# A two-layer mixture-of-experts block with attention between: the second router over more attention units, and scatters released one by one

## The edit

The second layer's router steps of quads 0 to 5 are placed by a table of units, one quad every eight units, the first at units 12 to 21 and the last at units 52 to 61. Each quad gets its own reciprocal root, during the attention. The second layer's scatters go one at a time, each behind a wait on a unit's semaphore: up to four in each eight units from unit 24 on, eight more from unit 40 on; 42 of the 64 stand inside the attention's loop, and 22 behind it and behind the root of the last two quads. The first layer's scatters get such waits too: the first 32 on router steps, the other 32 on the table and on expert pairs. The projections of queries and keys move to other units; their result is copied from bank 7 to SBUF by ScalarE (`take`), and the split into parts reads the copy. Statistics are split into `stats` and `moments` one unit apart.

```diff
 
-        def router_step(s, unit_of_first):
-
-            q, odd = divmod(s - unit_of_first, 2)
-            return q if not odd and 0 <= q < MERGED else None
-
-        def read_until(s):
-
-            return sum(2 * q + first <= s for q in range(MERGED) for first in (3, 5))
+        def router_at(n, step):
+
+            q, later = divmod(n - ROUTER_UNIT[step], 2 * GRP)
+            return q if later == 0 and 0 <= q < MERGED else None
+
+        def reads_until(n):
+
+            return sum(2 * GRP * q + ROUTER_UNIT[step] <= n for q in range(MERGED) for step in ("logits", "ranks"))
 
         last_results = by_token.rearrange("p (n c) -> p n c", c=C)
 
...
@@ -525,30 +527,38 @@
                 nc.gpsimd.tensor_tensor(parts[which][:, 2, :], rest[which][:, :], parts[which][:, 1, :],
                                         ALU.subtract).then_inc(a_low[which], 1)
 
+            def root(f, group, lo, hi):
+
+                pool.wait_ge(s_veps, f * len(GROUPS) + group + 1)
+                ts = slice(lo * QUAD, hi * QUAD)
+                nc.gpsimd.tensor_tensor(rstd[:, ts], veps[:, ts], neghalf[:, ts], ALU.pow).then_inc(s_rstd, 1)
+
+            def scatter(f, those, paces=None):
+
+                for j in those:
+                    q, c = j // (QUAD * TOPK), j
+                    if j % (QUAD * TOPK) == 0:
+                        pool.wait_ge(s_pos, f * NQ + q + 1)
+                    if paces is not None:
+                        pool.wait_ge(*paces[j - those[0]])
+                    pool.indirect_dma_start(
+                        out=rows_dram, out_offset=bass.IndirectOffsetOnAxis(ap=posi[:, c:c + 1], axis=0),
+                        in_=rows_of(f, q)[:, j // TOPK % QUAD, :], in_offset=None).then_inc(s_scat[q // QSIDE], 16)
+
+            def of_quads(lo, hi):
+                return range(lo * QUAD * TOPK, hi * QUAD * TOPK)
+
             for f in range(2):
-                def root(group, lo, hi):
-
-                    pool.wait_ge(s_veps, f * len(GROUPS) + group + 1)
-                    ts = slice(lo * QUAD, hi * QUAD)
-                    nc.gpsimd.tensor_tensor(rstd[:, ts], veps[:, ts], neghalf[:, ts], ALU.pow).then_inc(s_rstd, 1)
-
-                def scatter(q):
-
-                    pool.wait_ge(s_pos, f * NQ + q + 1)
-                    for i in range(QUAD):
-                        for k in range(TOPK):
-                            c = (QUAD * q + i) * TOPK + k
-                            pool.indirect_dma_start(
-                                out=rows_dram, out_offset=bass.IndirectOffsetOnAxis(ap=posi[:, c:c + 1], axis=0),
-                                in_=rows_of(f, q)[:, i, :], in_offset=None).then_inc(s_scat[q // QSIDE], 16)
-
                 if f == 0:
                     for group, (lo, hi) in enumerate(GROUPS[:-1]):
-                        root(group, lo, hi)
-                    scatter(0)
-                    root(len(GROUPS) - 1, *GROUPS[-1])
-                    for q in range(1, NQ):
-                        scatter(q)
+                        root(0, group, lo, hi)
+                    by_router = [pace for q in range(NQ - 1)
+                                 for pace in ((s_pos, q + 1), (s_xn, min(q + 3, NQ)), (s_mask, q + 2), (s_rank, q + 2), (s_xnT, min(q + 3, NQ)))[0:4 + (q >= 3)]]
+                    scatter(0, range(0, 4), by_router[0:4])
+                    root(0, len(GROUPS) - 1, *GROUPS[-1])
+                    scatter(0, range(4, 32), by_router[4:32])
+                    by_pairs = [(s_table, 2), (s_xTp, 1), (s_gu, 1), (s_y, 1)] + [(s_y, 2 + j * 2 // 3) for j in range(28)]
+                    scatter(0, range(32, 64), by_pairs)
 
                     pool.wait_ge(s_fixed, 4)
                     nc.gpsimd.memset(vz[:, :, :], 0.0).then_inc(s_pool, 1)
@@ -566,32 +576,52 @@
                     combine(1)
                     root_of_pair(1)
                     gather_pair(2, every, [(s_y, 2 * PAIRS)] * len(every))
-                    for x in range(1, B // 2):
-                        later, latest = x + 1 < B // 2, x + 2 < B // 2
-
-                        of_units = [(a_st, 8 * (x - 1) + n) for n in (2, 3, 4, 5, 6, 6, 7, 8)]
-                        if later:
-                            weigh(x + 1)
-                        parts_of(0, x)
-                        if later:
-                            add_result(x + 1, 0)
-                        parts_of(1, x)
-                        if later:
-                            add_result(x + 1, 1)
-                        if latest:
-                            gather_pair(x + 2, every[0:2], of_units)
-                        if later:
+                    combine(2)
+                    parts_of(0, 1)
+
+                    scattered = [0]
+                    for half in range(B // 2):
+                        n = 2 * GRP * half
+                        x, y = half + 1, half + 3
+                        paces = [(a_st, n + u) for u in (1, 3, 4, 5, 6, 7, 8, 8)]
+                        between = [(a_s, n + u) for u in (7, 8, 9, 10)]
+
+                        def move(those):
+                            if y < B // 2:
+                                gather_pair(y, those, paces)
+                            elif half >= 5:
+                                scatter(1, range(scattered[0], scattered[0] + len(those)), paces[those[0]:those[0] + len(those)])
+                                scattered[0] += len(those)
+
+                        def scatter_between(i):
+                            if half >= 3 and between[i][1] <= B // 2 * 2 * GRP:
+                                scatter(1, range(scattered[0], scattered[0] + 1), between[i:i + 1])
+                                scattered[0] += 1
+
+                        move(every[0:1])
+                        if x < B // 2:
+                            parts_of(1, x)
+                        move(every[1:2])
+                        if x + 1 < B // 2:
                             root_of_pair(x + 1)
-                        if latest:
-                            gather_pair(x + 2, every[2:8], of_units)
+                        move(every[2:3])
+                        scatter_between(0)
+                        move(every[3:4])
+                        scatter_between(1)
+                        move(every[4:5])
+                        if 0 < half <= MERGED:
+                            root(1, half - 1, half - 1, half)
+                        scatter_between(2)
+                        move(every[5:6])
+                        if x + 1 < B // 2:
+                            parts_of(0, x + 1)
+                        scatter_between(3)
+                        move(every[6:8])
+                        if y < B // 2:
+                            combine(y)
                 else:
-                    for group in range(MERGED // 2):
-                        root(group, 2 * group, 2 * group + 2)
-                    for q in range(MERGED - 1):
-                        scatter(q)
-                    root(MERGED // 2, MERGED, NQ)
-                    for q in range(MERGED - 1, NQ):
-                        scatter(q)
+                    root(1, MERGED, MERGED, NQ)
+                    scatter(1, range(scattered[0], NQ * QUAD * TOPK))
 
                     for q in range(NQ):
                         if q % QSIDE == 0:
...
@@ -604,11 +634,17 @@
                 act.wait_ge(a_Tp, x + 1)
                 nc.scalar.activation(xaT[:, :], bank[at][:, :], ACT.Identity).then_inc(a_xT, 1)
 
-            def high(which, x, at=7):
+            def take(which, x, at=7):
                 act.wait_ge(a_made[which], x + 1)
 
+                beyond_first(act, a_low[which], x)
+                nc.scalar.activation(rest[which][:, :], bank[at][:, :], ACT.Identity).then_inc(a_taken[which], 1)
+
+            def high(which, x):
+                act.wait_ge(a_taken[which], x + 1)
+
                 beyond_first(act, a_spread[which], x * 48)
-                nc.scalar.activation(parts[which][:, 0, :], bank[at][:, :], ACT.Identity).then_inc(a_high[which], 1)
+                nc.scalar.activation(parts[which][:, 0, :], rest[which][:, :], ACT.Identity).then_inc(a_high[which], 1)
 
             def evac_v(x, half, at=7):
                 act.wait_ge(a_v, x + 1)
...
                 dve.wait_ge(a_comb, x + 1)
-                ch.mark(nc.vector.memset(spare[:, :], 0.0))
+                ch.mark(nc.vector.memset(spare3[:, :], 0.0))
                 for i in range(QUAD):
                     ch.mark(nc.vector.bn_stats(a_st6[:, i, :], row(x, i)))
+
+            def moments():
                 settle()
                 for i in range(QUAD):
                     ch.mark(nc.vector.bn_aggr(a_mv[:, i, :], a_st6[:, i, :]))
@@ -777,12 +821,10 @@
                     last = nc.vector.tensor_scalar(xa[:, i, 0:LAST], row(x, i)[:, 0:LAST], a_mv[:, i, 0:1], a_rs[:, i:i + 1], ALU.subtract, ALU.mult)
                 last.then_inc(a_xn, 1)
 
-            def split_rest(which, x, at=7):
```

(130 more changed lines are left out.)

6 lines of the change are left out of this document (3 added, 3 removed).

## The computation

```python
x = x + 0.5 * moe(layernorm(x))
x = x + attention(layernorm(x))      # 16 heads of 8 channels, causal
x = x + 0.5 * moe(layernorm(x))

def moe(xt):                         # 16 experts, each 128 -> 2 x 128 -> 128
    logits = xt @ Wg.T + bg
    top_vals, top_idx = top_k(logits, 2)
    rw = softmax(top_vals)           # weights of the two experts of a token
    gate, up = (xt @ Wgu[e] + bgu[e])[..., ::2], (xt @ Wgu[e] + bgu[e])[..., 1::2]
    glu = min(gate, 7) * sigmoid(1.702 * min(gate, 7))
    out_e = ((clip(up, -7, 7) + 1) * glu) @ Wd[e] + bd[e]
    return sum over the two experts of rw * out_e
```

## The kernel as it stood

| | us |
|---|---|
| median of 3 runs | 658.58 |
| the profiled execution: its own time | 662.0 |
| its span (granted clock 0.895) | 660.1 |
| busy: TensorE, VectorE, ScalarE, GpSimd | 484.8, 513.2, 312.9, 335.0 |
| attention: first and last unit's final matmul (L1292) start at | 191.4, 473.0 |
| units' final matmuls in 247.90 to 280.10 and in 408.90 to 464.00 | 8, 10 |
| second layer's scatters: first waits 15.13 for its positions, starts | 437.02 |
| first layer's scatters: first start; last of all 64 starts | 19.8; 105.0 |

### Its profile

One profiled execution on the slowest core, in us unless ns is written; L12 is line 12 of the kernel. 1 busy time (PEld: TensorE's weight loads), 2 busy tenths in 40 slices (PEclk: granted clock), 3 DMA queues, 4 the chain that ended last, 5 costly groups with the idle time before them and its releaser, 6 DMA issues.

```text
span 660.1 us, 18958 instructions
## 1 busy us (share of the span) xinstructions
PE 484.8 (73%) x6235; PEld 334.2 (51%) x6235; DVE 513.2 (78%) x2562; ACT 312.9 (47%) x602; POOL 335.0 (51%) x332
## 2 busy tenths in 40 slices
PE   2344799998468999999999987898723899996000
PEld 2333588886335555555555544555412688885000
DVE  6889788896679898989898976978637688888412
ACT  1001588885235655555555542444301688884000
POOL 2677775263365554545455122046777400277773
PEclk9999999997869999999999997978955899998555
DMA  9951465563918081717262525001111455575432
GB/s 264 363 156 50 118 202 170 156 170 86 307 42 273 27 262 46 249 57 234 76 219 74 192 66 192 1 27 49 53 45 52 140 145 144 154 201 141 119 80 64
DMA packets 107231, 90.21 MB, mean 137 GB/s; under 512 B 11026, under 2 KB 99475, under 8 KB 106771
## 3 DMA queue, kind: packets, MB, share of 16 engines
q1 hardware_dynamic: 72850, 59.86, 29.3%
q0 software_dynamic: 8192, 16.79, 8.8%
q10 hardware_dynamic: 26112, 12.59, 6.5%
HBM read 47.25 MB, written 41.94 MB: 135 GB/s over the span
## 4 chain that ended last, share of the span: by engine, by line
PE 48%; DVE 26%; issue 10%; POOL 10%; ACT 3%; DMA 2%; SPq 1%; DVEq 0%; POOLq 0%; ACTq 0%
PE banks L1524 14%; DVE by_token L795 7%; PE banks L1535 6%; POOL by_token L486 5%; PE banks L1512 5%; POOL rows_by_expert L541 3%; PE banks L1458 3%; PE banks L1314 3%; PE banks L1290 2%; PE banks L1264 2%; DVE by_token L919 2%; PE banks L1450 2%; PE banks L1239 2%; DVE mparts L800 1%; PE banks L1255 1%
## 5 line engine op out<-in xcount | busy, mean ns | idle before, releaser
L795 DVE CUSTOM_DVE_ANT_0 by_token<-banks,konst_sb 128x128 f32<-128x128 f32 (+1 forms) x512 | 147.0, 352 | 8.7 <-PE banks L1214 7.7
L541 POOL DMA_INDIRECT rows_by_expert<-by_token,posi x120 | 118.2, 985 | 57.2 <-issue 35.1
L628 ACT ACTIVATE pT<-banks 128x1536 f32<-128x1536 f32 x64 | 92.8, 1450 | 48.6 <-PE banks L1292 48.6
L1524 PE MATMUL banks<-xT,pT 128*64 128x128 f32 x1536 | 108.6, 285 | 1.6 <-DVE gT L1132 1.5
L486 POOL DMA_INDIRECT yg<-results_by_tile,tilepos x64 | 61.7, 964 | 79.3 <-PE banks L1292 32.7
L729 ACT ACTIVATE pT<-w_experts 128x384 f32 x192 | 90.0, 516 | 23.2 <-PE banks L1535 7.7
L486 POOL DMA_INDIRECT by_token<-results_by_tile,tilepos x64 | 60.9, 952 | 69.3 <-DMA results_by_tile<-ysb 50.1
L1524 PEld LDWEIGHTS banks<-xT,pT 128*64 128x64 f32 x1536 | 85.0, 140 | 18.6 <-issue 17.9
L1535 PE MATMUL banks<-pT,gT 128*64 128x128 f32 x768 | 59.4, 276 | 2.9 <-DVE ysb L1146 2.9
L1146 DVE TENSOR_TENSOR ysb<-banks,w_experts 128x128 f32<-128x128 f32 x192 | 46.6, 283 | 15.1 <-issue 11.1
L1314 PE MATMUL banks<-pT,by_token 128*32 128x256 f32 (+1 forms) x1024 | 57.1, 342 | 0.0
(11 more groups left out here) (159 smaller groups left out, 1020.8 us busy)
## 6 DMA issues: line engine op xcount, KB each, us to landing
xt<-rows_by_expert SPq DMA_DIRECT2D x192, 64.0 KB
results_by_tile<-ysb ACTq DMA_DIRECT2D x96, 128.0 KB
q_stack<-q_by_part SPq DMA_DIRECT2D x8, 1024.0 KB, 6.6
k_stack<-k_by_part SPq DMA_DIRECT2D x8, 1024.0 KB, 6.3
q_by_part<-q_parts SPq DMA_DIRECT2D x16, 384.0 KB, 3.0
k_by_part<-k_parts SPq DMA_DIRECT2D x16, 384.0 KB
x_resident<-in_x SPq DMA_DIRECT2D x8, 256.0 KB, 5.6
w_experts<-in_w_gu SPq DMA_DIRECT2D x1, 2048.0 KB, 10.0
```

Source lines behind the costliest of these rows:

```text
L541: pool.indirect_dma_start(out=rows_dram, out_offset=bass.IndirectOffsetOnAxis(ap=posi[:, c:c + 1], axis=0), in_=rows_of(f, q)[:, i, :], in ...
L628: nc.scalar.activation(pT[:, s % 2, :], banks[:, 3:6, :].rearrange("p a q -> p (a q)"), ACT.Exp, scale=SCALE).then_inc(a_exp, 1)
L795: last = nc.vector.tensor_tensor_reduce(masked[:, (3 * g + qt) * P:(3 * g + 2 * qt + 1) * P], of, lag, 1.0, NEG * NEG_BELOW, ALU.add, ALU. ...
L1524: last = nc.tensor.matmul(bank[2 + k % 2][h * HALF:(h + 1) * HALF, at:at + P], w_tile[:, 2 * k + i, which * F + h * HALF:which * F + (h + ...
```

## Timing with the edit

Run time went up by 5.6%.

The changed kernel takes 696.55 us (median of 9 runs, 692.64 to 698.77) against 658.74 (10 runs): ratio 1.056, 95% interval 1.054 to 1.059. It is slower by 5.6%. The profiled execution took 695.34 us, its span is 693.5.

The account below looks back on a forecast made before the run. It took VectorE to bound the attention, 95% busy at 35 to 36 us per eight units. From 658.6 it took 9 for the tail, 9 for the units and 1 for the first layer: 640 us, between 620 and 660.

Parts of the forecast that it names:

- The last 16 units give back about 24 us: Last turn of the attention: 16 units at 5.5 us instead of 4.02, about 24 us given back.
- another 5 for pair work that is absent at the end: Attention's units: 5 us taken off their added time, for pair work absent at the end.
- Each earlier period of eight units grows by 3 to 4 us: Six attention periods, each 35 to 36 us with VectorE 95% busy: 3 to 4 more each, 20 us.
- The strongest other way: Attention: VectorE stays 89% busy, six periods grow to 39.3 us each, lower clock; about 664 us; slower had chance 0.11.
- The other order of projections saves 1.5 us: Attention's eight-unit periods: shorter bank holds take about 1.5 us off 35.0 us of VectorE work.
- The tail gives 9 us: Behind the attention: root ahead of the remaining scatters starts near 480 instead of 489.22, 9 us gained.
- The waits ahead of the first layer's scatters gain 0 to 1 us: First layer's pacing: 0 to 1 us gained, though its side-1 scatters may end late.

## Afterwards

### Why the prediction was wrong

It forecast 640 us (620 to 660), faster with a chance of 0.83; the kernel takes 696.55, 5.6% slower than 658.74. The main cause: the router's steps of the second layer were put on units of the attention where an accumulator bank (bank 7) already goes from TensorE to VectorE and back, and where VectorE now comes late to it. The attention grew from 281.6 to 304.6 us, and with the same steps at other units it took 284.1 (kernel 673.5 us). The second cause, in another stage: the waits put ahead of the first layer's scatters made them late; without those waits the kernel took 683.7 us. With both taken away it took 656.2 us, ratio 0.996 to the kernel before (0.994 to 0.998), so the two together account for the loss. They do not bring the forecast of 640: the attention is then 282.4 us, no shorter than before, and the stages outside it give only a few us.

- **The last 16 units give back about 24 us, and another 5 for pair work that is absent at the end.** The 24 was near: units 48 to 63 went from 87.4 to 62.9 us, 24.5 less. Part of two quads' router steps still runs in them, so the 24.5 is what is left after those; the 5 was taken from no row, and no run shows it apart.
- **Each earlier period of eight units grows by 3 to 4 us, 20 in all.** This is the step that failed. It was 9.5 us in the steady part (32.2 to 41.7), and units 0 to 48 took 47.6 us more. The size of VectorE's work was right: 33.5 us were reckoned for eight units, and one such period in the trace has 34.2 busy in 41.1. Wrong was that VectorE would be busy 95% of the period: it was 83%. The prediction spread the work over the period as if it could be put anywhere, but a router step takes its turn in bank 7, behind VectorE's division in one unit and behind the addition of the output projection in the next, and VectorE's own router work ahead of the division makes it late for that. TensorE's wait of the router's transposes for the division went from 5.1 to 14.4 us, and three of the eight steps from unit to unit grew by 4.2, 2.7 and 2.2 us while the others stayed within half a microsecond. Against the same steps with the router at other units, the first two lost 6.7 us: 1.8 because VectorE came late to the division, 2.9 by the router's turn in the bank, and 2.0 because TensorE, after standing still there for up to 2.7 us, was granted a clock of 0.66 for the next 5 us, where it had 1.00 with the router at the other units.
- **The strongest other way was VectorE staying at 89% busy, with 39.3 us for a period: 664.** The direction was seen; the prediction gave a slower kernel a chance of 0.11, and the time that it gave this way was 33 us short. Its reason was a share of busy time, and the runs show that this share is set by where the steps stand: at other units the same work ran at 89%, at the chosen ones at 83%.
- **The other order of projections saves 1.5 us in each period of eight units, by shorter holds of the bank.** Its sign depends on what runs beside it. With the router in the last 16 units as before, the new order made a period without router steps longer, 34.5 us for 32.2, and the attention 297.2 for 281.6. With the router spread at the chosen units it made the attention shorter, 304.6 for the 320.5 that the spread took alone. In the first case VectorE waited, 2.5 us in the period looked at, for GpSimd's sums ahead of statistics that had been moved up two units; why it helps in the second is open.
- **The tail gives 9 us, since the root no longer stands behind scatters.** Right in kind, 5 in size: the interval from unit 63 to the first output matmul of the second experts went from 47.4 to 42.5. The prediction put the root at 480, 7 us after the last score matmul; it starts 10.4 us after that, behind the last unit's exponentials, division, projection, addition and the two quads' statistics.
- **The waits ahead of the first layer's scatters gain 0 to 1 us.** They cost 12.8, by medians of two kernels (15.7 in the profiled executions, from the start to the first unit of the attention). The first experts need all of the first 32 scatters, and GpSimd was sending these one behind the other already, 1.26 us apart. A wait ahead of each can only push the last one back: nine were still to be sent from 61.57 us on, the 32nd started at 72.91 us in place of 64.00, and the first output matmul came 7.7 us later. The second 32 were held until the experts ran and then needed 1.27 us each. The last landed at 126.0 us, where the second side's first pair should have been turning near 124, and that cost 7.5 more. The prediction named this as a possible lateness and gave it no price.
- **The 42 scatters moved into the units cost the attention nothing.** The sum had no term for them, and rightly: without them the attention took 302.8 us for 304.6.

What stays open: the run at the other units moved TensorE's steps and VectorE's together, so the shares above are read from two traces and no run changed one alone. The third long step, behind the ranks, is not taken apart. At the other units one step of eight is still 6.6 us, the one whose unit holds the logits, the split of the keys and the statistics; in the period looked at VectorE stood 1.16 us there waiting for GpSimd.

### What to carry to other kernels

Before work is spread into a loop with idle time, list what each iteration does to the resource that the work shares with the loop, here one accumulator bank, and who must read it before it is free. In this kernel the iterations whose reader was the busiest engine were the wrong place, although that engine's total would have fitted: 304.6 us at them, 284.1 at others. A wait ahead of a transfer delays it and everything queued behind it: count back from the consumer that needs the last of them, at the queue's own rate, before pacing a queue that is already continuous.

### What the runs showed of the hardware

Some instructions of VectorE grow while GpSimd works on SBUF. The timeline of the changed kernel, VectorE and GpSimd only:

```profile
407.89 1.91 POOL L504 TENSOR_TENSOR yg<-yg,wts 128x1024 f32<-128x1024 f32 x1 [3.86 <-DMA yg<-results_by_tile,tilepos]
408.54 1.28 DVE L842 CAST mparts<-mraw 128x8 bf16<-128x8 f32 x1
409.85 0.17 DVE L844 TENSOR_TENSOR mparts<-mraw,mparts 128x8 bf16<-128x8 f32 x1
409.87 2.65 POOL L511 TENSOR_TENSOR x_resident<-x_resident,yg 128x512 f32<-128x512 f32 x2
...
411.43 1.24 DVE L1006 TENSOR_TENSOR oh<-konst_sb,mif 128x128 bf16<-128x128 f32 x1
```

The cast takes 0.17 us alone and 1.28 here, and ends where GpSimd's product ends (409.80). The comparison takes 0.30 alone and 1.24 here. The split of the keys read one operand from the bank before the change and took 0.69 us every time; with both operands in SBUF it took 0.68 or about 1.77, the longer time in one of the seven pairs inside the changed kernel's attention and in five of seven with the router at other units. The Trainium skill, page "SBUF — State Buffer", section "Who interferes with whom", says that a VectorE instruction with two SBUF inputs contends with a GpSimd instruction that reads SBUF, and that the order of issue decides which of the two is blocked. The traces agree for the comparison (0.30 and 1.24 us) and the split (0.68 and 1.76 us), each of which has two SBUF inputs and came second. The cast has one input and is no case of that sentence. The casts did not get worse with the change, 0.35 us in the mean before and 0.34 after. The comparison did: four of the attention's six took about 1.25 us, 5.6 us in all for 1.8 before, and the keys' split 5.9 for 4.8. That is 4.9 of the 6.3 us by which VectorE's busy time in the attention grew, and no more of the 23 us than that is shown for it.

An indirect transfer of 128 rows mostly occupies GpSimd for 0.96 to 0.97 us (1.00 in the mean of the changed kernel's scatters) with 0.30 between two, and in the two places where the landing is on the chain it came 2.24 and 2.25 us after the start of the issue.
